# Values products behind the first scores, histories moved by transfers, and a shorter last pass, in a kernel of local attention and a mixture of experts

### What does this kernel compute?

```python
OFFSETS = sorted(set(range(0, 33)) | {48, 64, 96, 128, 192, 256, 384})
xn = _ln(x, ln1_g, ln1_b)
q, k, v = jnp.split(xn @ qkv_w + qkv_b, 3, axis=-1)      # 16 heads of 16
scores = stack([einsum('bhnd,bhnd->bhn', q, _shift(k, delta, n)) for delta in OFFSETS]) * scale
scores = where(mask, -inf, scores + pos_bias)
alpha = softmax(scores)
out = sum(alpha[..., i, None] * _shift(v, delta, n) for i, delta in enumerate(OFFSETS))
gate = sigmoid(xn @ gate_w + gate_b)
x = x + out * gate @ out_w + out_b
x = x + gelu(_ln(x, ln2_g, ln2_b) @ fc1_w + fc1_b) @ fc2_w + fc2_b
x = _layernorm(x0 + x)                                    # x0: the layer's input
x = _layernorm(x + experts(x))                            # 16 experts, the best 2 of each token
```

### What does the change do?

- The values products of tiles 2 and 3 of a group (`values_gate`) leave the end of the pass before and stand behind the scores of unit 1 of the pass itself; their shifts and gates follow them.
- The histories of keys and values are moved by transfers in SBUF (`keep_history`) and no longer by VectorE.
- The scores of unit 0 of the next pass stand ahead of the last turn of the pass (`second_turn(i, 1)`).
- Second feed-forward products, the turns of the input and of the output, and VectorE's work beside them have other places in the pass, and the order of bank uses goes with it.
- The last pass no longer computes for a group that does not exist (`more`).

The diff, cut: the constants and lists of the passes ahead and behind, and lines that only add the condition `more(i)` elsewhere, are partly left out.

```diff
--- before
+++ after
@@ order of the uses of the linear banks @@
-BODY += [("f2", 0), ("count", 0), ("fs", 2), ("f2", 1), ("far", 2), ("oT", 0), ("f2", 2), ("ap", 0), ("fs", 3), ("f2", 3)]
-BODY += [("far", 3), ("oT", 1), ("ap", 1), ("yT", 0), ("xT", 0), ("xT", 1), ("q", 0), ("oT", 2), ("rt", 0), ("q", 1)]
-BODY += [("k", 0), ("ap", 2), ("yT", 1), ("k", 1), ("oT", 3), ("vg", 0), ("rt", 1), ("ap", 3), ("vg", 1), ("vg", 2)]
-BODY += [("fs", 0), ("nT", 0), ("nT", 1), ("vg", 3), ("far", 0)]
+BODY += [("vg", 2), ("vg", 3), ("f2", 0), ("count", 0), ("fs", 2), ("f2", 1), ("far", 2), ("oT", 0), ("ap", 0), ("fs", 3)]
+BODY += [("f2", 2), ("far", 3), ("oT", 1), ("f2", 3), ("ap", 1), ("xT", 0), ("yT", 0), ("xT", 1), ("q", 0), ("oT", 2)]
+BODY += [("rt", 0), ("q", 1), ("k", 0), ("ap", 2), ("yT", 1), ("k", 1), ("oT", 3), ("vg", 0), ("rt", 1), ("ap", 3)]
+BODY += [("vg", 1), ("fs", 0), ("nT", 0), ("far", 0), ("nT", 1)]
...
+def more(i):
+    return i + 1 < ITER
...
@@ -299,9 +304,9 @@
...
-        def shift_values(j):
-            for u in range(NT):
+        def shift_values(j, tiles):
+            for u in tiles:
                 sp.wait_ge(S["v_ready"], j * NT + (u + 1))
...
@@ -347,13 +352,27 @@
...
                 sp.dma_start(t[b * HALF:b * HALF + HALF], shifted).then_inc(S["near_loaded"], 16)
-        shift_values(0)
+        shift_values(0, (0, 1))
+        def keep_history(i):
+            sp.wait_ge(S["prod_ready"], i * NT + NT)
+            sp.wait_ge(S["s_full"], PRIMED + i * UNITS + 2)
+            sp.dma_start(kT[:, :, 0:HIST], kT[:, :, GT:GT + HIST]).then_inc(S["kh_loaded"], 16)
+            sp.wait_ge(S["facc_ready"], PRIMED + i * NT + NT - 1)
+            sp.wait_ge(S["pv_done"], PRIMED + i * QUADS + NT)
+            sp.wait_ge(S["vs_loaded"][NT - 1], i * 64 + 64)
+            for dst, src in ((v[:, 0:HT], v[:, NT:NT + HT]), (v64[:, 0], v64[:, NT]),
+                             (v64[0:CORNER, 1], v64[0:CORNER, NT + 1])):
+                sp.dma_start(dst, src).then_inc(S["vh_loaded"], 16)
         def one(i):
-            for u in range(NT):
-                sp.wait_ge(S["xn_ready"], i * NT + (u + 1))
-                load_tokens(i + 1, u)
+            if more(i):
+                for u in range(NT):
+                    sp.wait_ge(S["xn_ready"], i * NT + (u + 1))
+                    load_tokens(i + 1, u)
+            shift_values(i, (2, 3))
             for u in range(NT):
...
@@ -363,16 +382,20 @@
...
             sp.dma_start(xs_rows[bass.ds((i + E * REGION) * P, P)], zero[:]).then_inc(S["xs_zeroed"], 16)
+            if more(i):
+                keep_history(i)
             if fed(i):
                 store_rows(i - 1)
-            shift_values(i + 1)
+            if more(i):
+                sp.wait_ge(S["vh_loaded"], i * 48 + 48)
+                shift_values(i + 1, (0, 1))
...
             sp.wait_ge(S["y_stored"][u], PRIMED + 16 * ITER)
-            sp.wait_ge(S["x_loaded"][u], 16 * (ITER + 1))
-            sp.wait_ge(S["vs_loaded"][u], 64 * (ITER + 1))
+            sp.wait_ge(S["x_loaded"][u], 16 * ITER)
+            sp.wait_ge(S["vs_loaded"][u], 64 * ITER)
         sp.wait_ge(S["xs_zeroed"], 16 * ITER)
...
@@ -442,6 +465,9 @@
...
                 pe.wait_ge(S["negm_ready"], i * (4 * QUADS) + 8 * n)
+            elif fed(i):
+                pe.wait_ge(S["negm_ready"], i * (4 * QUADS))
+                pe.wait_ge(S["kh_loaded"], 16 * i)
             for k in range(4):
...
@@ -465,6 +491,8 @@
...
                 pe.wait_ge(S["oc_ready"], cnt(i, NT, u))
+                if u == 0 and fed(i):
+                    pe.wait_ge(S["vh_loaded"], 48 * i)
             pe.wait_ge(S["pT_ready"], PRIMED + i * QUADS + (m + 1))
...
@@ -539,12 +569,10 @@
...
         pe.wait_ge(S["bq4_ready"], 2)
+        scores(0, 0)
...
-            pe.wait_ge(S["k_ready"], i * KC + KC)
-            pe.wait_ge(S["q_ready"], i * KC + KC)
-            scores(i, 0)
             for m in range(4):
...
@@ -566,43 +596,56 @@
...
                 weigh(i, 2 * n - 2)
-                if 2 <= n < 2 + NT and fed(i):
+                if n == 1:
+                    values_gate(i, 3)
+                if n in (2, 3) and fed(i):
                     second_product(i, i - 1, n - 2)
+                if n in (5, 6) and fed(i):
+                    second_product(i, i - 1, n - 3)
                 weigh(i, 2 * n - 1)
...
                     out_proj(i, n // 2 - 2)
+                if n == 6 and more(i):
+                    input_turn(i, i + 1, 0)
                 if n == 7 and fed(i):
                     y_turn(i, i - 1, 0)
+                if n == 7 and more(i):
+                    input_turn(i, i + 1, 1)
             turn(i, QUADS - 2)
-            input_turn(i, i + 1, 0)
             turn(i, QUADS - 1)
-            input_turn(i, i + 1, 1)
             weigh(i, QUADS - 2)
             weigh(i, QUADS - 1)
-            channels(i, i + 1, "q", 0)
+            if more(i):
+                channels(i, i + 1, "q", 0)
             out_turn(i, NT - 2)
...
                 router(i, i - 1, 0)
-            channels(i, i + 1, "q", 1)
-            channels(i, i + 1, "k", 0)
+            if more(i):
+                channels(i, i + 1, "q", 1)
+                channels(i, i + 1, "k", 0)
             out_proj(i, NT - 2)
...
                 y_turn(i, i - 1, 1)
-            channels(i, i + 1, "k", 1)
+            if more(i):
+                channels(i, i + 1, "k", 1)
             out_turn(i, NT - 1)
-            values_gate(i, 0)
+            if more(i):
+                values_gate(i, 0)
             if fed(i):
...
             out_proj(i, NT - 1)
-            values_gate(i, 1)
-            values_gate(i, 2)
-            far_sums(i, i + 1, 0)
+            if more(i):
+                values_gate(i, 1)
+                far_sums(i, i + 1, 0)
             second_turn(i, 0)
+            if more(i):
+                far_turn(i, i + 1, 0)
+                pe.wait_ge(S["k_ready"], i * KC + 2 * KC)
+                pe.wait_ge(S["q_ready"], i * KC + 2 * KC)
+                scores(i + 1, 0)
             second_turn(i, 1)
-            values_gate(i, 3)
-            far_turn(i, i + 1, 0)
...
@@ -647,14 +690,14 @@
...
             lin_wait_full(act, i, "k", KC - 1)
-            act.wait_ge(S["hist_done"], i * 4 + 1)
+            act.wait_ge(S["kh_loaded"], 16 * (i + 1))
             act.activation(kT[:, KC - 1, HIST:], lin_bank(i, "k", KC - 1)[:, 0:GT], ACT.Identity, bias=bkc[:, KC - 1:KC], scale=1.0
...
-        def gates(j):
-            for u in range(NT):
+        def gates(j, tiles):
+            for u in tiles:
                 act.wait_ge(S["v_ready"], j * NT + (u + 1))
...
@@ -744,22 +787,29 @@
...
                     turned_out(i, m // 4 - 2)
+                if m == 3:
+                    gates(i, (2, 3))
                 if m == 15 and fed(i):
...
             value_sums(i, NT - 1)
-            queries(i, 0)
+            if more(i):
+                queries(i, 0)
             turned_out(i, NT - 2)
-            queries(i, 1)
+            if more(i):
+                queries(i, 1)
             if fed(i):
                 turned_y(i, 1)
-            last_keys(i)
+            if more(i):
+                last_keys(i)
             turned_out(i, NT - 1)
-            far_copied(i, 0)
+            if more(i):
+                far_copied(i, 0)
             second_turned(i, 0)
+            if more(i):
+                gates(i + 1, (0, 1))
             if fed(i):
...
             second_turned(i, 1)
-            gates(i + 1)
...
@@ -831,6 +881,8 @@
...
             pool.wait_ge(S["vs_loaded"][u], i * 64 + 64)
+            if fed(i):
+                pool.wait_ge(S["vh_loaded"], 48 * i)
             pool.wait_ge(S["osum_ready"], cnt(i, NT, u))
...
@@ -873,8 +925,9 @@
...
             stand(pool, S["pool_held"])
-            corner_mask(bass.ds((i + 1) % HALVES, 1))
-            norm(0, i + 1, 0, NT, "mv1_ready", "eps1", "rstd1")
+            if more(i):
+                corner_mask(slice((i + 1) % HALVES, (i + 1) % HALVES + 1))
+                norm(0, i + 1, 0, NT, "mv1_ready", "eps1", "rstd1")
             far_values(i, 1)
...
@@ -886,11 +939,14 @@
...
-            pool.wait_ge(S["q_ready"], i * KC + 2 * KC)
-            pool.wait_ge(S["k_ready"], i * KC + 2 * KC)
-            products(i, NT)
+            if more(i):
+                pool.wait_ge(S["q_ready"], i * KC + 2 * KC)
+                pool.wait_ge(S["k_ready"], i * KC + 2 * KC)
+                pool.wait_ge(S["kh_loaded"], 16 * (i + 1))
+                products(i, NT)
             norm(1, i, NT - 1, NT, "mv2_ready", "eps2", "rstd2")
-            products(i, NT + 1)
+            if more(i):
+                products(i, NT + 1)
             for u in range(NT):
...
@@ -1166,23 +1223,27 @@
...
                         route_second(i - 2)
-                    first_stats(i + 1, 0)
-                    first_stats(i + 1, 1)
+                        route_weights(i - 2)
+                    if more(i):
```

(110 more changed lines are left out.)

### What does the profiler show before the change?

The page is one execution under the profiler, slowest core; times in us unless marked ns, Lnnn a source line. Parts: engine busy times, 40 slices in busy tenths (PEclk is TensorE's granted clock), DMA queues, the critical chain, the costliest instruction groups (busy, mean ns, idle before and its releaser), DMA issues. The chain is left out here.

```text
span 2429.0 us, 51967 instructions
## 1 busy us (share of the span) xinstructions
PE 1883.1 (78%) x15678; PEld 1365.7 (56%) x15679; DVE 1326.5 (55%) x5272; ACT 970.7 (40%) x2430; POOL 1382.6 (57%) x2022
## 2 busy tenths in 40 slices
PE   1899999888899988889998888989843888885000
PEld 0657666565757656575665657566533777774000
DVE  1545464645546464554646456464635666665555
ACT  0544444444444444544444444444401444442000
POOL 2656575656657565665756567575632333334776
PEclk9788888888888898988889888898966999998555
DMA  5110111201010120101012010111127333333564
GB/s 127 40 39 10 39 37 30 65 17 49 23 43 30 37 61 21 50 23 44 32 35 65 19 48 23 44 35 32 45 81 254 104 104 105 104 104 116 174 175 147
DMA packets 147680, 159.76 MB, mean 66 GB/s; under 512 B 24400, under 2 KB 137744, under 8 KB 147216
## 3 DMA queue, kind: packets, MB, share of 16 engines
q1 hardware_dynamic: 125200, 113.07, 15.7%
q0 software_dynamic: 13056, 35.67, 4.9%
q10 hardware_dynamic: 9216, 8.39, 1.0%
HBM read 80.70 MB, written 57.41 MB: 57 GB/s over the span
## 5 line engine op out<-in xcount | busy, mean ns | idle before, releaser
L992 DVE CUSTOM_DVE_ANT_0 sbias<-s_ps,near,negmf 128x128 f32<-128x128 f32 x1024 | 288.0, 346 | 390.9 <-PE s_ps L451 386.3
L675 ACT COPY pT<-t_ps 128x512 f32<-128x512 f32 x256 | 148.8, 581 | 467.9 <-PE t_ps L460 459.9
L668 ACT ACTIVATE prob<-sbias,negm 128x128 f32<-128x128 f32 x1024 | 325.5, 394 | 15.4 <-DVE negm L992 15.2
L499 PE MATMUL lin<-w_f,hT 128*128 128x256 f32 x1024 | 275.8, 430 | 30.1 <-DVE xx L1044 30.1
L499 PEld LDWEIGHTS lin<-w_f,hT 128*128 128x128 f32 x1024 | 216.9, 217 | 68.6 <-DVE xx L1044 33.2
L472 PE MATMUL o_ps<-v,pT 128*64 128x17 f32 x4096 | 194.8, 231 | 66.6 <-ACT pT L675 58.4
L817 POOL TENSOR_TENSOR prod<-qf,kT 128x256 f32<-128x256 f32 x330 | 237.6, 754 | 14.3 <-ACT qm L644 14.3
L472 PEld LDWEIGHTS o_ps<-v,pT 128*64 128x64 f32 x4096 | 171.1, 164 | 123.8 <-ACT pT L675 76.4
L460 PE MATMUL t_ps<-cst,prob 128*128 128x128 f32 x1024 | 199.6, 336 | 44.1 <-ACT prob L668 44.1
L394 PE MATMUL lin<-xn2T,w_f 128*128 128x512 f32 x512 | 229.6, 599 | 0.0
L843 POOL TENSOR_TENSOR facc<-facc,fprod 128x256 f32<-128x256 f32 x256 | 186.4, 728 | 20.1
(11 more groups left out here) (174 smaller groups left out, 3580.8 us busy)
## 6 DMA issues: line engine op xcount, KB each, us to landing
xe<-slot_rows SPq DMA_DIRECT2D x144, 128.0 KB, 2.0
expert_rows<-eeo SPq DMA_DIRECT2D x144, 128.0 KB, 1.7
v<-v SPq DMA_DIRECT2D x136, 68.0 KB, 2.0
x_in<-in_L_attn_x SPq DMA_DIRECT2D x68, 128.0 KB, 2.3
x_res<-in_L_attn_x SPq DMA_DIRECT2D x64, 128.0 KB, 3.3
y_rows<-y SPq DMA_DIRECT2D x64, 128.0 KB, 1.7
ew<-in_L_ffn_W SPq DMA_DIRECT2D x8, 1024.0 KB, 13.8
cyt<-y_rows SPq DMA_DIRECT2D x64, 128.0 KB, 2.7
```

The costliest lines, as they stand in the source:

```text
L499: mm = pe.matmul(lin_bank(i, "f2", u)[:, 0:D], hT[:, m, u * P:u * P + P], w_f2[:, m], start=(m == 0), stop=(m == FF_TILES - 1))
L668: ins = act.activation(prob[:, r, k], sbias[:, r, k], ACT.Exp, bias=negm[:, u % 2, h:h + 1], scale=-1.0)
L675: act.copy(pT[:, m % RINGS].rearrange("p k q -> p (k q)"), t_ps[m % 2][:]).then_inc(S["pT_ready"], 1)
L992: dve.tensor_tensor_reduce(sbias[:, r, k], s_ps[m % 2][:, k * P:k * P + P], bias[:, h], 1.0, negmf[:, u % 2, h:h + 1], ALU.add, ALU.min, n ...
```

### What were the times without the change?

| what | value |
|---|---|
| median of 3 runs | 2430.6 us (2428.63 to 2430.75) |
| the profiled execution, its own time and its span | 2430.81 us, 2429.0 us |
| busy over the span: PE, DVE, ACT, POOL | 78%, 55%, 40%, 57% |
| one pass, from the scores at 1007.91 us to those six passes on at 1642.74 us | 105.8 us |
| busy from 980 to 1090 us, of 110: PE, DVE, ACT, POOL | 97.77, 61.36, 51.52, 71.21 us |
| granted TensorE clock of that stretch, share of full | 0.89 |
| TensorE's waits from 400 to 1500 us by producer: for pT, for prob, for a bank (DVE xx), for xn, for oc | 33.8, 29.4, 21.5, 11.6, 4.9 us |
| first feed-forward product behind the last pass | at 1748.35 us |

### Did it help?

Run time went up by 1.5%.

The changed kernel took 2467.08 us (median of 4 runs, 2461.85 to 2468.86) against 2429.61 us of the kernel before: a ratio of 1.0153, 95% interval 1.0134 to 1.0173. It is slower by 37 us, and lies outside the predicted range of 2350 to 2428 us. The profiled execution took 2461.85 us, the shortest of the four, with a span of 2460.1 us.

A forecast was written before the change was run, and what follows sets the result against it. TensorE was taken to bound the pass, busy about nine tenths of 105.8 us. From 2430.6 us, 22 for 15 passes and 12 for last pass and prologue came off: about 2396 us, range 2350 to 2428.

The forecast's parts named there:

- The late rows: Sync queue: residual rows load only behind the shifts of tiles 2 and 3; GpSimd about 9 us late, catching up in later waits.
- start of GpSimd's additions: GpSimd within a pass: its additions to the residual rows start near 1039 instead of 1015.83 us.
- end of the last scatter: GpSimd's eighth scatter ends about 1 us late, and VectorE's row y, ahead of unit 7's scores, is late with it.
- the filled gaps: TensorE inside a pass: moved values and second products fill gaps and waits, offering about 4 us a pass; 1.5 kept.
- new waits: End of the pass: last turn and next pass's first product lose what stood behind them, costing about 2 us.
- The last pass: End of the passes: sheds turns, channel products and values products, so the feed-forward begins about 10 us earlier than 1748.35.
- The prologue: Ahead of the passes: claimed to give 2 to 3 us more.
- the first turn's gap: TensorE ahead of the pass's first turn: the values product of tile 2 fills the 2.48 us gap.
- waits for banks of the second products: TensorE's second feed-forward products: moved, so that a 0.95 us wait for a bank closes.
- One gap that was to close: TensorE behind a second product: the 1.69 us gap left there closes when the second products are moved.
- The strongest way to the other side: Late residual rows make GpSimd the pacemaker: each pass grows 2 us, time about 2448 us; chance of slower 0.15.

### Why was the prediction wrong?

**The main cause** of the slowdown is the place of the load of the residual rows, the rows of the layer's input that are added to the output of attention; GpSimd first adds a bias to them. In the changed kernel the sync engine, which works in order, issues it behind the shifts of tiles 2 and 3, whose values now exist only in the middle of unit 1. GpSimd waits 23.50 us for the rows. With that load alone moved ahead of the shifts, the changed kernel takes 2376.09 instead of 2467.08 us; with the load alone made late in the kernel before, that one takes 32 us longer. The second cause is the new order at the end of the pass: the two input turns stand ahead of the last two turns of the probabilities, their banks are used in another order, and VectorE copies the first of them ahead of tile 1's residual. Put back alone, the old order gives 39 us (2427.97 us), and put back beside the early load 52 us more (2323.91 us). What is then left of the change is good for 105 us against the 2428.6 us of the kernel before.

**The late rows were seen, their price was not.** The prediction put the start of GpSimd's additions at 1039 us where the pass's feed-forward starts at 1008.95, thus 30.1 us behind it; measured were 29.5 (1059.68 less 1030.15). It put the end of the last scatter about 1 us late; counted from the pass's first feed-forward product it ended at 69.7 us, and at 69.0 before. Both held. The step that failed is the next: of 4 us that the filled gaps offer it took off 2 for new waits and kept 1.5 a pass, which leaves about half a us a pass for the late rows. The runs showed 4.8 us a pass with the new order at the end (103.70 with the load early, 108.49 with it late) and 6.0 with the old one (100.30 and 106.34). Late rows cost 1.4 us a pass even in the kernel before, where nothing had been made shorter. A scatter as late as before is not free when all that stands before it has been made shorter: with the rows loaded early the last scatter begins 5.9 us earlier in the pass. The comparison that was wanted is not with the old pass but with the pass that the change would otherwise give. Nor is the scatter the only place where GpSimd's lateness reaches others: between 400 and 1500 us VectorE waited 61 us in all for the far sums (16 before), and TensorE 15.4 us for the products of tile 2, a wait that was not there before, 1.60 us in the pass that begins at 1030.15 us. Which of the three waits (for the scatter, for the far sums, for the products) costs how much was not taken apart.

**A wait for a bank at the end of the pass was not in the sum.** The 2 us a pass that the prediction took off stood for the last turn and the first product of the next pass, which lose what stood behind them. Those two waits came to 4.8 and 11.6 us in the ten passes from 400 to 1500 us, 1.6 a pass, so this size held. Missing was the wait of the second input turn for a bank that VectorE frees with tile 1's residual: 24.1 us in the same ten passes (4.1 before), 3.00 us in the pass from 1030.15 us. The prediction looked at what the moved turns leave behind, not at which bank they take and which instruction frees it. The new order costs 2.15 us a pass while GpSimd is late (108.49 against 106.34) and 3.40 when it is not (103.70 against 100.30). The run that puts the old order back undoes the places of the turns, the order of their banks and the place of VectorE's copy together, so the price is that of the three.

Half clock comes with this wait. In that pass the granted clock was 0.50, the 1.2 GHz level, from 1107.6 to 1120 us, behind waits of 2.11 and 1.23 us, and TensorE worked only 1.90 us of the first 4.90, which hold the wait of 3.00 us. The turn that waited took 1.08 or 1.09 us, its length at that clock, in each of the 14 passes that have it, with the load early too; with the old order put back alone it took over 1.0 us in 3 of the 14, with both put back in 5, and in the kernel before in 8. The page "TensorE: Matmul & The Clock Gate" of the Trainium skill, section "HAM oscillation — how this bites in real kernels", describes a matmul kernel in which TensorE waits for a transfer in every round and starts each round at the lower clock. The trace agrees in part: the lower clock comes back in each pass at this turn, but here behind short waits for VectorE and ScalarE. How far the lower clock reaches differs. In the pass from 1030.15 us the first queries product (1116.19 us) still ran at half and took 3.78 us, where the kernel before had 1.00, the 2.4 GHz level, from 1091.3 to 1103 us, and 1.98 us for the product. It takes over 3.2 us in 7 of 15 passes of the changed kernel and in 2 of the kernel before, but with the old order put back alone still in 6, so the order does not account for it.

**The last pass, taken as 10 us, gave 3.4** (104.57 to 101.12 us). The 10 us were there, but behind the late rows: with the rows loaded early it takes 93.4 us, 11.2 less than before, of which 2.7 are what every other pass gains in that run too.

**The prologue, taken as a gain of 2 to 3 us, was a loss of 3.5** by the first feed-forward product of pass 2: in pass 0, without feed-forward work to stand between, TensorE waited 7.05 us for GpSimd's products behind the late rows. With early rows pass 2 begins at 249.53 instead of 264.75 us.

**What was right:** the first turn's gap closed (2.48 to 0.57 us), and TensorE's waits for banks of the second products fell from 21.5 to 12.3 us between 400 and 1500 us. One gap that was to close (1.69 us) only moved to the unit from which the second product was taken. The 4 us a pass that the change was to offer were taken too small: with the load early and the old order at the end the pass is 6.0 us shorter than before (106.35 to 100.30), with the granted clock from 400 to 1500 us at 0.94 instead of 0.90. The strongest way to the other side was named with late residual rows as its cause, 2 us a pass and 2448 us, at a chance of 0.15. The kernel did lose 2.14 us a pass, but that this number came out is in part luck: the late rows cost more than twice as much, the rest of the change gained more, and the order at the end, which was not in that account, took its part. The gain that it still counted at the prologue and most of that at the last pass were lost besides.

How much of the 105 us each other part gives (the values products behind the scores, the histories by transfers, the scores ahead of the last turn, the shorter last pass) was not taken apart.

### What carries over to other kernels?

When a transfer is moved, read the whole program of the engine that issues it: whatever stands behind it in that order is moved too. Here shifts that had to be late made a load late whose buffers had been free for 21 us (GpSimd's last use of them ended at 1036.2 us, the load was issued at 1057.26). The Trainium skill, page "DMA: Bandwidth & Descriptors", section "Rules for kernel authors", advises to issue a transfer early and to wait on its semaphore late, so that its fixed setup cost overlaps with work. The runs agree that issuing early pays, with 91 us; what was hidden here is above all the time behind the shifts.

Judge an engine's slack against the pass that the change is to give, not against the old one: an engine that is as late as before can hold a shortened pass near its old length. And when work moves that takes a shared bank, look up which instruction frees that bank and what stands ahead of it, before counting what the move fills.

### What did the runs show that was not expected?

With early rows the sync engine's queue shows 2.40 us for four shifts of values in a row, 0.60 us for each of these small transfers; four residual tiles take 2.00 us in the changed kernel. The eight shifts ahead of the late load took 6.40 us of the queue, waits between them included; at 0.60 us each they would be 4.8 us, an estimate.

Two causes, each undone alone, gave 91 and 39 us, and together 143. The extra lies in the passes: the order at the end is worth 2.15 us a pass while GpSimd holds the pass, and 3.40 when it does not, 16 us over the 13 passes; the last pass gives 5 us of that back. The granted clock from 400 to 1500 us was 0.90 before, 0.89 in the changed kernel, 0.91 with early rows, 0.89 with the old order alone and 0.94 with both undone. That the clock makes the extra is not shown.
